# Softmax shift of the first attention moved from VectorE to TensorE, a new order on all engines, and fewer routing instructions in both layers

**Profiler page.** How to read it: one execution, slowest core, us unless ns; L and a number is a source line. 1 busy time by engine, 2 the same in 40 slices (tenths; PEclk the granted TensorE clock), 3 DMA queues, 4 the chain that set the end, 5 groups by cost and what they waited for, 6 DMA issues and landing times.

```text
span 414.1 us, 7848 instructions
## 1 busy us (share of the span) xinstructions
PE 345.3 (83%) x2256; PEld 271.7 (66%) x2256; DVE 250.0 (60%) x862; ACT 166.8 (40%) x418; POOL 156.7 (38%) x241
## 2 busy tenths in 40 slices
PE   6688987897999798989996999989999965889830
PEld 3335555665655687878535898978999963778720
DVE  4974766665446688878145666866876455345421
ACT  0236554544457355545464354444354310122110
POOL 5701254555585544340475305336210213111042
PEclk9869888667555999999999899999999975699975
DMA  8999200000003688883211000001000003688512
GB/s 231 283 286 275 72 26 27 26 28 25 27 26 98 216 240 249 250 248 101 70 51 33 25 2 27 7 27 32 9 2 8 6 8 98 222 262 272 167 56 59
DMA packets 45921, 43.25 MB, mean 104 GB/s; under 512 B 4584, under 2 KB 41056, under 8 KB 45888
## 3 DMA queue, kind: packets, MB, share of 16 engines
q1 hardware_dynamic: 29504, 27.31, 22.3%
q0 software_dynamic: 4096, 9.18, 7.1%
q10 hardware_dynamic: 12288, 6.36, 5.3%
HBM read 25.92 MB, written 16.91 MB: 103 GB/s over the span
## 4 chain that ended last, share of the span: by engine, by line
PE 54%; DVE 14%; DMA 11%; issue 8%; POOL 4%; ACT 4%; POOLq 1%; SPq 1%; ACTq 1%; another core or an unknown queue 0%; DVEq 0%
PE bank_T L1371 7%; PE bank_S L1660 6%; DMA xin<-dispatched 4%; PE bank_M L1470 4%; PE bank_M L1432 4%; PE bank_S L1362 4%; DMA shared<-wp_dram 3%; PE bank_S L1693 3%; PE bank_O L1392 3%; PE bank_M L1392 3%; DVE negmax L978 2%; DVE scratch L984 2%; PE bank_S L1357 2%; DVE XA L967 2%; PE bank_O L1403 2%
## 5 line engine op out<-in xcount | busy, mean ns | idle before, releaser
L1660 PE MATMUL bank_S<-xeT,shared 128*128 128x256 f32 (+1 forms) x256 | 52.8, 341 | 5.8 <-DMA shared<-wp_dram 5.8
L569 POOL TENSOR_SCALAR var_eps<-mv 128x1 f32<-128x1 f32 (+1 forms) x25 | 5.9, 238 | 128.7 <-DVE mv L947 128.6
L606 POOL DMA_INDIRECT G<-expert_out,yslot x40 | 38.7, 968 | 28.8 <-DMA expert_out<-yo 17.2
L693 ACT ACTIVATE PT<-bank_T 77x512 f32<-77x512 f32 x64 | 37.5, 590 | 29.0 <-PE bank_T L1371 26.2
L1371 PE MATMUL bank_T<-C,scratch 128*77 128x128 f32 x256 | 45.9, 312 | 0.3 <-ACT scratch L707 0.2
L598 POOL DMA_INDIRECT dispatched<-XN,slot_u x40 | 40.2, 1005 | 13.9 <-issue 10.2
L1660 PEld LDWEIGHTS bank_S<-xeT,shared 128*128 128x128 f32 x256 | 38.9, 199 | 9.7 <-issue 6.8
L484 POOL DMA_DIRECT2D xin<-dispatched x36 | 23.6, 657 | 50.7 <-PE bank_T L1648 27.4
L707 ACT ACTIVATE scratch<-scratch 128x308 f32<-128x308 f32 x64 | 29.0, 454 | 29.8 <-DVE scratch L984 29.0
L1371 PEld LDWEIGHTS bank_T<-C,scratch 128*77 128x77 f32 x256 | 35.6, 173 | 5.4 <-issue 5.4
L978 DVE TENSOR_REDUCE negmax<-bank_S 128x4 f32<-128x308 f32 x64 | 30.0, 469 | 7.6 <-PE bank_S L1362 6.0
(11 more groups left out here) (207 smaller groups left out, 725.8 us busy)
## 6 DMA issues: line engine op xcount, KB each, us to landing
shared<-wp_dram SPq DMA_DIRECT2D x16, 514.0 KB, 4.8
dispatched<-zeros SPq DMA_DIRECT2D x8, 1024.0 KB, 10.3
shared<-wp_dram SPq DMA_DIRECT2D x32, 193.0 KB, 3.0
expert_out<-yo ACTq DMA_DIRECT2D x16, 256.0 KB, 3.3
xin<-dispatched POOLq DMA_DIRECT2D x24, 128.0 KB, 3.6
xin<-dispatched SPq DMA_DIRECT2D x8, 128.0 KB, 3.4
expert_out<-yo ACTq DMA_DIRECT2D x8, 128.0 KB, 4.3
xin<-dispatched POOLq DMA_DIRECT2D x12, 64.0 KB, 4.3
```

What stands on the lines that cost most here:

```text
L606: nc.gpsimd.indirect_dma_start(out=G[:, b % 2, k, :] if layer == 0 else G[:, b // 4, b % 4, :], out_offset=None, in_=ys_dram[layer], in_of ...
L693: nc.scalar.activation(dst, src, func, **kw).then_inc(freed[bk], 1)
L1660: ins = nc.tensor.matmul(bank[hbk][:, 128 * unit * c:128 * unit * (c + 1)], wbuf[:, q, 128 * c:128 * c + 128], xeT[:, u0:u0 + unit, :], st ...
```

**Timings so far.**

- time, median of 3 runs: 422.56 us (421.53 to 430.52)
- the profiled execution's own time: 415.81 us
- its span: 414.1 us, 7848 instructions
- TensorE matmul busy: 345.3 us (83%)
- VectorE busy: 250.0 us (60%), 862 instructions
- ScalarE busy: 166.8 us (40%), 418 instructions
- GpSimd busy: 156.7 us (38%)
- granted TensorE clock, mean: 0.861 of full speed
- chain that ended last: TensorE 54%, VectorE 14%, DMA 11%, issue 8%

**Reference program.**

```python
# first attention, per batch: q 128x8 and k, v 77x8 for each of 16 heads
attn = jnp.einsum('bhnd,bhmd->bhnm', q * scale, k)
attn = jax.nn.softmax(attn, axis=-1)
out = jnp.einsum('bhnm,bhmd->bhnd', attn, v)
x = x + out.transpose(0, 2, 1, 3).reshape(B, N, C) @ proj_w + proj_b
# first experts: top 4 of 16; second experts: top 1 of 8 (gate = the largest probability)
vals, idx = jax.lax.top_k(logits, K)
gates = jax.nn.softmax(vals, axis=-1)
```

**Patch.** In the first attention VectorE now finds the maxima of two groups in one instruction (`maxima`) and writes the negated maxima to a mostly zero tile. TensorE transposes that tile (`shiftT`) into unused columns of an S bank, ScalarE copies it to SBUF (`nm_out`), and TensorE adds it to the scores in PSUM by a matmul with a 0/1 matrix (`bias`; 32 rows, 128x308 out for each group). ScalarE's exp reads PSUM, and it now is what frees the bank. The matrix is a new input, loaded at the start. The order of the loop is new on TensorE, VectorE and ScalarE. In both layers `choose` and `place` lose some small instructions, the gates' exponentials are taken once for all batches, and `tables` handles all batches in one instruction where it had eight.

```diff
-            def shift(layer, b, g):
+            def maxima(b, m):
+                for g in (2 * m, 2 * m + 1):
+                    dve.wait_ge(filled[f"S{g}"], J(f"S{g}", "scores", 0, b, g))
...
+                nm = NM[:, b % 2, m, 64 * m:64 * m + 64].rearrange("p (g w) -> p g w", w=32)
+                nc.vector.tensor_reduce(nm[:, :, 0:GH],
+                                        bank_S[:, 2 * m:2 * m + 2, 0:GM].rearrange("p g (h m) -> p g h m", h=GH),
+                                        AX_X, ALU.max, negate=True).then_inc(nm_ready, 1)
+
+            def shift(b, g):
```

```diff
+            def exps_0(b, g):
+                act.wait_ge(biased, NG * b + g + 1)
+                nc.scalar.activation(P[:, b % 2, g, :], bank[f"S{g}"][:, 0:GM], ACT.Exp, scale=float(HD[0]) ** -0.5)\
+                    .then_inc(freed[f"S{g}"], 1)
+
+            def nm_out(b, m):
+                rows = slice(64 * m, 64 * m + 64)
+                act.wait_ge(nmT_filled, 2 * b + m + 1)
+                nc.scalar.activation(NMT[rows, :], bank[f"S{2 * m}"][rows, 384:512], ACT.Copy).then_inc(nmT_ready, 1)
...
+                def shifted_exps(b, m):
+                    nm_out(b, m)
+                    for g in (2 * m, 2 * m + 1):
+                        exps_0(b, g)
+
+                shifted_exps(0, 0)
+                shifted_exps(0, 1)
                 for b in range(B + 2):
                     now, following, last, routed = b < B, b + 1 < B, 0 <= b - 1 < B, 0 <= b - 2 < B
-                    if last:
-                        uT_out(b - 1)
                     if now:
                         pT_out(0, b, 0)
+                        pT_out(0, b, 1)
...
-                    if now:
-                        pT_out(0, b, 1)
-                    if following:
-                        exps(0, b + 1, 0)
                     if last:
                         oT_out(0, b - 1, 0)
...
                     if now:
                         pT_out(0, b, 2)
+                        pT_out(0, b, 3)
                     if following:
-                        exps(0, b + 1, 1)
-                    if routed:
-                        gate_exps(0, b - 2)
+                        shifted_exps(b + 1, 0)
+                    if now:
+                        uT_out(b)
+                    if following:
+                        shifted_exps(b + 1, 1)
```

```diff
+            def shiftT(b, m):
...
+                pe.wait_ge(nm_ready, 2 * b + m + 1)
+                nc.tensor.matmul(bank[f"S{2 * m}"][:, 384:512], NM[:, b % 2, m, :], ident, is_transpose=True,
+                                 start=False, stop=True, skip_group_check=True).then_inc(nmT_filled, 1)
+
+            def bias(b, m):
+                if b == 0:
+                    pe.wait_ge(ld_b, LD_B)
+                pe.wait_ge(nmT_ready, 2 * b + m + 1)
+                for g in (2 * m, 2 * m + 1):
+                    r = slice(32 * g, 32 * g + 32)
+                    nc.tensor.matmul(bank[f"S{g}"][:, 0:GM], NMT[r, :], ind_sb[r, :], start=False, stop=True,
+                                     skip_group_check=True)\
+                        .then_inc(biased, 1)
...
                     routed = 0 <= b - 2 < B
-                    if following:
-                        scores(0, b + 1)
                     if now:
                         probsT(0, b, 0)
+                        probsT(0, b, 1)
                     if last:
                         uT(b - 1)
...
                     if now:
-                        probsT(0, b, 1)
                         pv(0, b, 0)
+                    if following:
+                        scores(0, b + 1)
                     if last:
                         outT(0, b - 1, 0)
...
                     if now:
+                        pv(0, b, 1)
                         probsT(0, b, 2)
                     if routed:
                         logits(0, b - 2)
+                    if now:
+                        probsT(0, b, 3)
+                    if following:
+                        shiftT(b + 1, 0)
...
                     if now:
-                        pv(0, b, 1)
+                        pv(0, b, 2)
                     if last:
                         proj(0, b - 1)
...
+                    if following:
+                        bias(b + 1, 0)
+                        shiftT(b + 1, 1)
                     if now:
-                        probsT(0, b, 3)
-                        pv(0, b, 2)
+                        pv(0, b, 3)
+                    if following:
+                        bias(b + 1, 1)
                     if routed:
                         rank(0, b - 2)
```

VectorE's order in the first attention, and the routing:

```diff
                     if following:
-                        shift(0, b + 1, 0)
-                        shift(0, b + 1, 1)
+                        maxima(b + 1, 0)
+                        maxima(b + 1, 1)
                     if routed:
                         choose(0, b - 2)
                     if last:
                         proj_out(0, b - 1)
-                    if following:
-                        shift(0, b + 1, 2)
                     if routed:
                         place(0, b - 2)
-                    if following:
-                        shift(0, b + 1, 3)
                     if last:
                         normed(0, b - 1)
...
-                src = top8[:, 0:4] if layer == 0 else lg[:, 0:8]
-                nc.vector.tensor_scalar(vdif[:, b, 0:(4, 8)[layer]], src, top8[:, 0:1], None, ALU.subtract)\
-                    .then_inc(vdif_ready, 1)
...
-                else:
-                    link(nc.vector.tensor_copy(mask[:, b, 0:e], hot[:, b, 0, 0:e]))
...
-                nc.vector.tensor_tensor(posm[:, 0:e], bank[bk][:, 0:e], C[:, C_RB:C_RB + e], ALU.add)\
+                nc.vector.tensor_tensor(prod[:, b % 2, 0:k, 0:e], hot[:, b, 0:k, 0:e],
+                                        bank[bk][:, None, 0:e].to_broadcast([128, k, e]), ALU.mult)\
                     .then_inc(freed[bk], 1)
                 dve.wait_ge(freed[bk], n)
-                link(nc.vector.tensor_tensor(prod[:, 0:k, 0:e], hot[:, b, 0:k, 0:e],
-                                             posm[:, None, 0:e].to_broadcast([128, k, e]), ALU.mult))
-                link(nc.vector.tensor_reduce(slot_f[:, b, 0:k], prod[:, 0:k, 0:e], AX_X, ALU.add))
-                nc.vector.tensor_copy(slot_u[:, b, 0:k], slot_f[:, b, 0:k]).then_inc(slot_ready, 1)
+                nc.vector.tensor_reduce(slot_u[:, b, 0:k], prod[:, b % 2, 0:k, 0:e], AX_X, ALU.max).then_inc(slot_ready, 1)
...
-                for b in range(B):
-                    ins = nc.vector.tensor_tensor(gfp[:, b, 0:k, 0:e], hot[:, b, 0:k, 0:e],
-                                                  region_shift[:, None, 0:e].to_broadcast([128, k, e]), ALU.mult)
-                link(ins)
+                link(nc.vector.tensor_tensor(gfp_r, hot_r, region_shift[:, None, 0:e].to_broadcast([128, bk, e]), ALU.mult))
```

More of the change, by code:

```diff
@@ L59 @@
 C_NH = C_PL + 2 * C_PL_W
-C_ALL = C_NH + 1
+C_RS = C_NH + 1
+C_ALL = C_RS + 32
 def shape_constants():
@@ L81, in shape_constants, with head_rows @@
     return c
-BANK = ({"xnT": "M", "pv": "OOOO", "u": "O", "oT": "M", "logits": "M", "proj": "M", "rank": "M"},
+def head_rows():
+    c = np.zeros((128, GH, M), np.float32)
+    for p in range(128):
+        if p % 32 < GH:
+            c[p, p % 32] = 1
+    return c
+BANK = ({"xnT": "T0", "u": "O", "oT": "T1", "logits": "M", "proj": "M", "rank": "M"},
         {"xT": "M", "q": "M", "xnT": "O", "pv": "OMMO", "oT": "O", "logits": "O", "proj": "M", "rank": "O"})
@@ L265, in sem @@
             return ctx.enter_context(nc.semaphore(name))
-        bank = {n: ctx.enter_context(nc.psum_tensor(f"bank_{n}", [128, 512], F32))
-                for n in ("S0", "S1", "S2", "S3", "T0", "T1", "O", "M")}
+        bank_S = ctx.enter_context(nc.psum_tensor("bank_S", [128, NG, 512], F32))
+        bank = {f"S{g}": bank_S[:, g, :] for g in range(NG)}
+        bank |= {n: ctx.enter_context(nc.psum_tensor(f"bank_{n}", [128, 512], F32)) for n in ("T0", "T1", "O", "M")}
         filled = {n: sem(f"filled_{n}") for n in bank}
@@ L328, in build @@
         negmax = sb("negmax", [128, NG, GH])
+        NM = sb("NM", [128, 2, 2, 128])
+        NMT = sb("NMT", [128, 128])
         recip = sb("recip", [128, NG, NH])
@@ L398, in build @@
         exp_done = sem("exp_done")
+        nm_zeroed = sem("nm_zeroed")
+        nm_ready = sem("nm_ready")
+        nmT_filled = sem("nmT_filled")
+        nmT_ready = sem("nmT_ready")
+        biased = sem("biased")
+        pv_done = sem("pv_done")
+        ut_ready = sem("ut_ready")
         rt_stats = sem("rt_stats")
@@ L432, in product, with chosen, count_before @@
             return bk, J(bk, what, layer, b, n)
-        def pvjob(layer, b, g):
-            return product("pv", layer, b, g if layer else 0)
+        def chosen(layer, b):
+            return hot[:, b, 0, 0:E[1]] if layer else mask[:, b, :]
+        def count_before(b, e):
```

(113 more changed lines are left out.)

81 lines of the change are left out of this document (36 added, 45 removed).

**After the run.** The edit cost 4.7% of the run time.

The changed kernel takes 444.64 us (median of 10 runs, 439.17 to 450.38) against 423.85 us before (10 runs, 418.52 to 430.52). The ratio is 1.0466, with a 95% interval of 1.0403 to 1.0528: slower by 4.7%, about 20 us. Medians and ranges are of all runs, while ratios and their intervals compare only each kernel's faster runs (within 1.5% of its fastest), since runs at a lower granted clock take longer. The traced execution of the kernel before (415.81 us) is faster than any of these ten, so the two traces lie 30.0 us apart (spans 414.1 and 444.1) where the medians lie 21 apart.

A forecast was written before the change was run, and what follows sets the result against it. It took TensorE and VectorE taking turns in the first attention as the bound. Gains of 1 us over six turns, 3 in the first turn and 2 in routing made 6 us (1.4%): 417 us, range 407 to 427.

The forecast's parts named there:

- The first turn, taken as the long one: First attention, 28.23 to 41.84 us: without VectorE in its chain this 13.6 us turn becomes like the others, 3 us less.
- A turn was to gain 0.2 us: First attention's loop: 5.2 us of TensorE and ScalarE replace 4.7 of VectorE, less 0.7 overlap; 1 us over six turns.
- 0.7 of overlap: First attention's turns: transposes ahead of the scores partly overlap VectorE's run of choice, projection, shift and placing, put at 0.7 us.
- The strongest way to the other side: First attention: four more bias matmuls and two transposes cost TensorE 1.8 us in all eight turns, 433 us; slower by over 2%: 0.10.
- Routing was to save nearly 2 us: End of routing, both layers: three or four small instructions dropped at each, with `tables` nearly 2 us saved.
- the 0.8 forecast there: Each end of routing: dropping three or four small instructions saves 0.8 us with gaps.

**Why the prediction was wrong.**

The kernel was forecast at 417 us, 1.4% faster, and came out 4.7% slower. The main cause: a turn of the first attention's loop is bounded by TensorE with its hand-overs to ScalarE as much as by VectorE, so taking the shift off VectorE freed almost nothing, while sending the maxima through TensorE and ScalarE lengthened the turn. With the shift left out of every engine, in the new order and with the new routing, the kernel took 413.1 us against 425.7 before, and a turn still 10.4 us against 10.7 (granted clock 0.80 against 0.84): in this order that is all that taking the shift off VectorE could bring to such a turn. With the maxima's way through TensorE and ScalarE a turn takes 12.8 us at a similar clock (0.77).

What the way costs has two parts, each measured at nearly equal granted clock. One is the bias itself, the matmul that adds the negated maxima to the scores: cut from 308 columns to 4, the turn falls from 12.8 to 11.6 us, and at the low clock from 15.7 to 14.2. The other is where ScalarE takes the second copy of the maxima. It stands behind two exps and the copy of the products, TensorE waits 1.02 us for it ahead of the second bias, and the next turn's transposes come behind that bias in TensorE's stream, so they wait with it. With both copies (and both transposes of the maxima) ahead of the exps, and nothing left out, the turn falls from 12.8 to 11.75 us and from 15.7 to 14.45, and the kernel from 1.047 to 1.016 times the time before: two thirds of the loss. Leaving out both copies and TensorE's waits for them shortens such a turn no further (11.7 us), so in the turns it is the place of the copy, not the copy, that costs. The total without copies was lower still, 422.9 us beside 425.7 before, where both copies first took 434.3 beside 431.0; in the traces that difference does not lie in the loop (seven turns of 78.1 and 74.8 us).

The price depends on the clock. At a granted clock of 1.00 one and the same turn, the first with routing, took 8.95 us with the routing alone changed, 9.23 with the whole change, 8.55 with both copies first and 8.52 with no shift at all. At 0.50 to 0.53 a later turn took 11.7 us with the routing alone changed and 15.7 with the whole change. So against the old attention the change costs some 0.3 us in a turn at the upper level of the clock and 4 us at or near the lower, as far as these single turns show.

Point by point:

- **The first turn, taken as the long one: 13.6 us, of which 3 would go.** This step failed by misreading. Two turns lie between the two score matmuls at 28.23 and 41.84 us, of 6.3 and 7.3 us by their transposes: in these turns there is no routing yet, and of the chain VectorE holds nothing in the first and 3.4 us in the second. They were the shortest of the loop. With the change they took 10.7 and 11.2 us, since the round trip is paid in every turn: 8.2 us lost in place of 3 gained. Part of that is the clock, 0.66 and 0.81 against 0.73 and 1.00; at 1.00, cut at the copies of the products, the second of them took 7.5 us before and 9.2 in another execution of the change.
- **A turn was to gain 0.2 us: 5.2 us of TensorE and ScalarE in place of 4.7 us of VectorE, less 0.7 of overlap.** The mechanism was named rightly, the sum was not. From the end of a turn's last transpose (86.37) to the next turn's first (92.56) the chain shows 6.2 us: the second bias took 1.30 us where 0.78 was put, since the clock fell to 0.50 as it began (the first took 0.77 at 1.00). The rank matmuls (0.97 us), which stand ahead of the next transposes in TensorE's stream, and a product and the projection (0.85) were left out, while the last two exps (0.91), which were counted, are not in the chain. The transposes and products ahead took 6.5 us (79.86 to 86.37), not the 5.3 that the sum comes to, 6.0 less 0.7: the overlap of 0.7 us is not there, and the first product waits 0.46 us until VectorE has normalised the batch before (its last read of that bank ends at 83.14 us, the product starts at 83.19). So 12.7 us stood in place of the forecast 10.5.
- **One clock for all turns.** The sum took no account of the clock. In the kernel with the old attention and the new routing a fall from 0.76 to 0.50 made a turn 1.0 us longer (10.7 to 11.7); with the change, from 0.73 to 0.53, 2.9 us (12.8 to 15.7). A likely reading is that VectorE's run had hidden part of a slow TensorE, and that the new chain through TensorE hides none of it; no experiment tests that by itself.
- **The strongest way to the other side: TensorE pays 1.8 us more in every turn, 433 us.** This term was near the mark (1.2 to 1.5 us for the bias; eight times 1.8 us on 422.6 us is 437, and the prediction does not say what brings it to 433), but it was held against a gain that did not exist, and the waits came on top.
- **Routing was to save nearly 2 us.** Not contradicted: the routing part alone took 418.2 us against 425.7, but the ranges overlap (414.6 to 421.0 and 417.5 to 433.2), so that it saves more than was forecast is not shown. From the last logits to the expert table in the second layer the change needs 5.3 us (367.89 to 373.17) and the kernel before needed 6.0 (340.63 to 346.64): 0.7 us, close to the 0.8 forecast there.

Not settled: turns at nearly equal clock account for some 8 us (7 turns of 1.0 to 1.3 us) of the 13 us that the earlier second copy brought. The rest is probably the clock, which changes from one execution to the next. With TensorE's idle stretch ahead of the second bias filled by eight small matmuls the kernel took 443.0 us beside 451.2 for the change, and seven turns took 84.6 and 82.6 us against 91.0 and 90.9. This points to the clock, but the intervals of the totals overlap, so it is not shown that the wait lowers it.

**What to carry to other kernels.**

Before work is moved off an engine, mark every turn of the loop in the trace and see how long it would be without that work: here leaving the shift out altogether shows a ceiling of 0.3 us a turn at a clock of 0.80. In a hand-ordered stream a crossing is paid where the waiting instruction stands, so a small copy that another engine needs belongs ahead of long work that nobody waits for. Compare variants by turns at the same granted clock; the total alone hid 1.2 us a turn of the narrow bias. Price added TensorE work at the lower clock too: here the change cost 0.3 us in a turn at 1.00 and 4 us in one near 0.50.

**What the runs showed of the hardware.**

With the routing alone changed, TensorE had a matmul running through the whole of a turn of 11.68 us, by the modelled ends, at a granted clock of 0.50, the lower of its two levels. Turns at 0.50 and at 1.00 stand side by side in several of these traces, and the turns between (0.73 to 0.84) hold some of both levels: in the turn of the changed kernel from 79.86 us the clock was 0.50 until about 83.6 us, then 1.00 until about 90.4. The Trainium skill, "TensorE: Matmul & The Clock Gate", section "Part 1: The HAM clock gate", lists two states, 1.2 and 2.4 GHz, and a third only for three or more busy cores of a die, which is not the case here; the turns at 0.50 and 1.00 agree with that.

The biases of two groups, of 32 rows each, took 0.77 us together, and the scores of four groups, of the same shape, 0.73 us (at 87.94 and 83.79 us, in one turn of the changed kernel, both at a granted clock of 1.00): half the work in the same time. The groups lie in different rows of the array, and four in the time of two means that they ran at once. The Trainium skill, the same page, section "Part 3: Packing small matmuls", says that such matmuls run concurrently, and the trace agrees (0.73 us for four groups, 0.77 for two). In the changed kernel exp of 128x308 took 425 ns from PSUM and 458 from SBUF.
